# Folded keys laid out so that each bank's part of a row starts on a multiple of 64 bytes

### What does this kernel compute?

```python
Qh = (Q @ W_Q).reshape(B, Lq, H, D_K).transpose(0, 2, 1, 3)
Kh = (K @ W_K).reshape(B, Lk, H, D_K).transpose(0, 2, 1, 3)
Vh = (V @ W_V).reshape(B, Lk, H, D_V).transpose(0, 2, 1, 3)
scores = jnp.einsum('bhqd,bhkd->bhqk', Qh, Kh) / jnp.sqrt(jnp.float32(D_K))
scores = scores + jnp.triu(jnp.full((Lq, Lk), NEG_INF, jnp.float32), k=1)
attn = jax.nn.softmax(scores, axis=-1)
ctx = jnp.einsum('bhqk,bhkd->bhqd', attn, Vh)
out = ctx.transpose(0, 2, 1, 3).reshape(B, Lq, H * D_V) @ W_O
x = Q + out
mu, var = mean(x), mean(square(x - mu))          # over the last axis
return (x - mu) * rsqrt(var + LN_EPS) * ln_gamma + ln_beta
```

### What was edited?

The three banks' parts of a row of folded keys begin at columns 0, 320 and 784 in place of 0, 308 and 770, and a row has 1248 columns in place of 1232. In bytes the parts began at 0, 1232 and 3080 of a row of 4928, and begin at 0, 1280 and 3136 of a row of 4992. The 12, 2 and 2 columns between them are not used. `A_PARTS` grows from 4928 to 4992 columns, and what lies behind it in `a_room`, among them the raw weights of the prologue, moves by 256 bytes; the room itself grows by 512 bytes. The matmuls have the same number and the same columns as before. The line that defines the view `a`, which nothing uses, goes.

```diff
-        A_PARTS, W_PARTS = 2 * ND * HK, 2 * ND * H * DH
+        A_AT = [0, 320, 784]
+        A_PITCH = 1248
+        assert all(at % 16 == 0 for at in A_AT + [A_PITCH])
+        A_PARTS, W_PARTS = 2 * ND * A_PITCH, 2 * ND * H * DH
...
-        a_rows = a_room[:, :].rearrange("p (w n) -> p w n", n=HK)
+        a_rows = a_room[:, :].rearrange("p (w n) -> p w n", n=A_PITCH)
...
-        def bank_cols(s):
-            return HEADS[s][0] * LK, HEADS[s][1] * LK
+        def bank_width(s):
+            return (HEADS[s][1] - HEADS[s][0]) * LK
...
         def a_piece(b, part, c, s):
-            j0, j1 = PAIRS[s]
-            return a_rows[:, bass.ds(a_slot(b, part) * ND + c, 1), j0 * PW:j1 * PW].rearrange(
+            return a_rows[:, bass.ds(a_slot(b, part) * ND + c, 1), A_AT[s]:A_AT[s] + bank_width(s)].rearrange(
                 "p a (j n) -> p (a j) n", n=PW)
...
-                    last = nc.tensor.matmul(s_bank[s][:, 0:hi - lo], xt[par][:, st, c, :],
-                                            a_rows[:, bass.ds(a_slot(b, mv) * ND + c, 1), lo:hi].rearrange("p a n -> p (a n)"),
+                    last = nc.tensor.matmul(s_bank[s][:, 0:n_cols], xt[par][:, st, c, :],
+                                            a_rows[:, bass.ds(a_slot(b, mv) * ND + c, 1),
+                                                   A_AT[s]:A_AT[s] + n_cols].rearrange("p a n -> p (a n)"),
                                             start=(i == 0), stop=(i == len(pairs) - 1))
```

More of the change, by code:

```diff
@@ L92, in build @@
         vo_room = sb("vo_room", [P, 2 * NC * D], F32R)
-        a = a_room[:, :].rearrange("p (w c n) -> p w c n", w=4, c=ND)
-        a_rows = a_room[:, :].rearrange("p (w n) -> p w n", n=HK)
+        a_rows = a_room[:, :].rearrange("p (w n) -> p w n", n=A_PITCH)
         vo = vo_room[:, :].rearrange("p (c s n) -> p s c n", s=2, c=NC)
@@ L378, in scores_bank @@
             def scores_bank(n, par, s, b, first=False):
-                lo, hi = bank_cols(s)
+                n_cols = bank_width(s)
                 if first:
```

### What did one profiled run look like?

The page is one execution under the profiler, slowest core; times in us unless marked ns, Lnnn a source line. Parts: engine busy times, 40 slices in busy tenths (PEclk is TensorE's granted clock), DMA queues, the critical chain, the costliest instruction groups (busy, mean ns, idle before and its releaser), DMA issues.

```text
span 304.5 us, 7366 instructions
## 1 busy us (share of the span) xinstructions
PE 296.4 (97%) x1924; PEld 270.4 (89%) x1924; DVE 218.6 (72%) x574; ACT 249.2 (82%) x1227; POOL 215.4 (71%) x331
## 2 busy tenths in 40 slices
PE   7999999999999999999999999999999999999992
PEld 8999898999999988999999998999999989999982
DVE  3777897776666996666666976666668976666684
ACT  4999798988887798888887788899885987878770
POOL 1678733988887547888885777988885576666754
PEclk9999999999999999999999999999999999999999
DMA  7950000111111011111111101111111111111000
GB/s 213 343 176 3 3 0 24 58 43 52 53 52 41 29 55 55 54 52 52 53 52 52 53 22 54 50 38 49 52 52 54 53 53 54 52 51 31 25 31 34
DMA packets 18764, 17.67 MB, mean 58 GB/s; under 512 B 1840, under 2 KB 18736, under 8 KB 18736
## 3 DMA queue, kind: packets, MB, share of 16 engines
q1 hardware_dynamic: 18736, 17.36, 18.6%
HBM read 13.16 MB, written 4.19 MB: 57 GB/s over the span
## 4 chain that ended last, share of the span: by engine, by line
PE 91%; ACT 3%; DVE 2%; issue 1%; POOL 1%; POOLq 0%; DVEq 0%
PE o_bank L419 35%; PE s_bank L388 33%; PE t_bank L407 11%; PE s_bank L299 2%; PE t_bank L299 2%; PE s_bank L305 1%; PE t_bank L328 1%; PE t_bank L375 1%; ACT probs L510 1%; PE o_bank L299 1%; ACT vo_all L494 1%; PE s_bank L328 1%; PE o_bank L375 1%; DVE neg_max L721 1%; PE o_bank L328 1%
## 5 line engine op out<-in xcount | busy, mean ns | idle before, releaser
L510 ACT ACTIVATE probs<-s_bank,neg_max 128x77 f32<-128x77 f32 x512 | 160.1, 348 | 40.6 <-DVE neg_max L721 40.4
L896 POOL TENSOR_TENSOR probs<-probs,inv_sum 128x462 f32<-128x462 f32 (+1 forms) x94 | 85.6, 923 | 54.5 <-DVE inv_sum L726 54.5
L388 PE MATMUL s_bank<-a_room,xt 128*128 128x462 f32 (+1 forms) x576 | 121.1, 355 | 0.0
L510 ACT ACTIVATION_READ_ACCUMULATOR probs<-s_bank,neg_max 128x1 f32 x512 | 116.9, 228 | 0.0
L419 PE MATMUL o_bank<-vo_room,pt 128*128 128x256 f32 (+1 forms) x640 | 115.9, 335 | 0.1
L419 PEld LDWEIGHTS o_bank<-vo_room,pt 128*128 128x128 f32 x640 | 101.3, 188 | 15.0 <-ACT pt L518 0.5
L388 PEld LDWEIGHTS s_bank<-a_room,xt 128*128 128x128 f32 x576 | 94.7, 189 | 5.8 <-issue 0.2
L721 DVE TENSOR_REDUCE neg_max<-s_bank 128x6 f32<-128x462 f32 (+1 forms) x96 | 55.4, 577 | 12.6 <-PE s_bank L388 12.0
L726 DVE RECIPROCAL inv_sum<-exp_sum 128x6 f32<-128x6 f32 (+1 forms) x96 | 17.4, 181 | 52.6 <-ACT probs L510 52.6
L659 DVE TENSOR_TENSOR pt<-t_bank,pt 128x512 fp32r<-128x512 f32 (+1 forms) x96 | 51.6, 593 | 0.0
L518 ACT ACTIVATE pt<-t_bank 128x512 fp32r<-128x512 f32 (+1 forms) x96 | 44.1, 547 | 1.1 <-PE t_bank L407 1.1
(11 more groups left out here) (95 smaller groups left out, 252.0 us busy)
## 6 DMA issues: line engine op xcount, KB each, us to landing
xt_raw<-in_x_t_dram SPq DMA_DIRECT2D x32, 128.0 KB, 2.0
x_res<-in_x_dram SPq DMA_DIRECT2D x32, 128.0 KB, 2.0
out_dram<-o_tile SPq DMA_DIRECT2D x32, 128.0 KB, 1.7
raw_k<-in_L_xattn_W_K_dram SPq DMA_DIRECT2D x4, 256.0 KB, 4.7
raw_q<-in_W_Q_t_dram SPq DMA_DIRECT2D x4, 256.0 KB, 6.3
raw_v<-in_L_xattn_W_V_dram SPq DMA_DIRECT2D x4, 256.0 KB, 6.8
raw_o<-in_L_xattn_W_O_dram SPq DMA_DIRECT2D x4, 256.0 KB, 7.3
ctx_raw<-in_ctx_t_dram SPq DMA_DIRECT2D x1, 308.0 KB, 3.1
```

The costliest lines, as they stand in the source:

```text
L388: last = nc.tensor.matmul(s_bank[s][:, 0:hi - lo], xt[par][:, st, c, :], a_rows[:, bass.ds(a_slot(b, mv) * ND + c, 1), lo:hi].rearrange("p ...
L510: last = nc.scalar.activation(probs[par][:, h * LK:(h + 1) * LK], s_bank[s][:, (h - h0) * LK:(h - h0 + 1) * LK], ACT.Exp, bias=neg_max[:, ...
L896: nc.gpsimd.tensor_tensor(view, view, inv_sum[:, par, h0:h1].unsqueeze(2).to_broadcast([P, h1 - h0, LK]), ALU.mult).then_inc(scaled, 1)
```

### How long did it take before?

| what | before |
|---|---|
| median of 3 runs | 306.0 us (305.9 to 306.1) |
| profiled execution, its own time | 306.46 us |
| its span, 7366 instructions | 304.5 us |
| mean granted TensorE clock | 0.998 |
| TensorE matmul busy | 296.4 us (97%) |
| ScalarE busy | 249.2 us (82%) |
| VectorE busy | 218.6 us (72%) |
| GpSimd busy | 215.4 us (71%) |
| TensorE's share of the chain that ended last | 91% |
| of it the mix, L419 | 35% |
| of it the scores, L388 | 33% |
| of it the transposes of the probabilities, L407 | 11% |

### What happened to the run time?

Change in run time: +0.43%.

The changed kernel takes 307.56 us (median of 9 runs, 306.63 to 308.21), the kernel before 306.07 us in 9 runs beside it. The ratio is 1.0043, with a 95% interval of 1.0032 to 1.0054: slower by 1.3 us, between 1.0 and 1.7. The profiled execution took 307.8 us, its span is 305.9 us where before's was 304.5, with the same 7366 instructions, the same granted clock of 0.998, and TensorE at 97% of the span again.

A forecast was written before the change was run, and what follows sets the result against it. The prediction took TensorE to bound the kernel, about 7.9 us per tile over 32 tiles. Its one term, at most 0.5 us from the score matmuls and probably none, left 305.9 us, between 304.8 and 306.6 us.

The forecast's parts named there:

- TensorE bounds the kernel, tile after tile: Mid run, the chain that ended last is TensorE alone: about 7.9 us per tile, 32 tiles.
- a start off the 64-byte boundary costs the score matmuls little or nothing: 384 score matmuls of 462 columns change; at most 1.3 ns each, 0.5 us, and probably none of it.
- The rival priced at 3.9 us: Score matmuls: the whole 10 ns is a start-address price on the path, 384 times; ends at 302.1 us; faster by over 0.2%, chance 0.22.
- The 10 ns: Score matmuls of 462 columns: mean 380 ns against 370 on the aligned mixes' line, the most alignment could be charged with.
- the typical score matmul of 462 columns lies 1 or 2 ns above that line: Median over all score matmuls, 371 ns, put within 1 or 2 ns of the aligned mixes' line, 370 ns at 462 columns.
- the rest of the 10 ns sits in a few long ones behind the transposes: The score matmuls' excess sits in a few long ones, up to 457 ns, most likely the first after the transposes.
- GpSimd's writes are no matter: The 24 low parts GpSimd writes into this room take 23.6 us in all, off the chain; saving there moves nothing.
- it alters only where the moving operand of the score matmuls starts: Moving keys within SBUF removes no instruction or column; 12 of 18 score matmuls per tile change, 384 in all.
- a term for the score matmuls alone: The only saving counted: at most 384 times 1.3 ns, 0.5 us, on the score matmuls of 462 columns.
- a ruler for the cost of a column: Mixes read aligned rows: from 256 to 512 columns they grow from 278 to 392 ns, 0.445 ns a column.

### Why was the prediction wrong?

The prediction said no measurable change, 305.9 us in a range of 304.8 to 306.6. The time was 307.56 us, a ratio of 1.0043 (1.0032 to 1.0054), slower and outside the range.

The main cause of the outcome: with the folded keys in rows of another length and the banks at other starts, the mixes, which read no keys, follow the score matmuls at a slower pace. They take 3486 ns per tile from start to start in place of 3447, and the chain of waits has 3.49 us for each where it alternated between 3.42 and 3.47. A tile grows by 30 ns, from 7937 to 7967 (the scores give 6 ns back and the transposes 3), which over 32 tiles is 0.95 us of the 1.3 us that the ratio stands for. The chain over the steady part, 236.59 us before and 237.54 after, says 0.95 us too. The other 0.3 us aren't explained; single executions of the changed kernel lie between 306.63 and 308.21 us. In the two that were profiled one further difference, 0.46 us in the prologue, is a matter of the execution and not of the layout: TensorE's granted clock of 1.00 began at 6.36 us in one and at 7.36 us in the other.

Point by point:

- That TensorE bounds the kernel, tile after tile, was right. The chain is TensorE alone in the steady part in both kernels, which is why a longer mix reaches the end.
- That a start off the 64-byte boundary costs the score matmuls little or nothing was right. Their mean duration went from 380 to 379 ns, and all 18 of a tile from 3453 to 3447 ns. The rival priced at 3.9 us, that a start off the boundary costs 10 ns, falls with that. The 10 ns are what 462 columns take above the line through the mixes' aligned operands (278 ns for 256 columns and 392 for 512, so 370 for 462), and 379 ns is still 9 above it. In rows of one length bank 1's six matmuls are even slower on the boundary (1262 ns) than off it (1251 ns).
- That the typical score matmul of 462 columns lies 1 or 2 ns above that line was a misreading. The 371 ns are the median over both shapes; the 384 of 462 columns alone have a median of 373 ns, 3 ns above the line, and 372 ns after the change. That the rest of the 10 ns sits in a few long ones behind the transposes was right: 31 of the 384 take 454 or 457 ns, and with the transposes moved behind all scores one is left.
- That GpSimd's writes are no matter was right: 996 ns each before, 989 after, off the chain in both.
- The step that failed is the one that limited the account: "it alters only where the moving operand of the score matmuls starts", and so its sum holds a term for the score matmuls alone. The missing term is what the change does to the matmuls behind them, 39 ns per mix. The prediction read the mixes' rows only as a ruler for the cost of a column, and took their own time as given. The sign that it isn't stood in the same chain, one tile on: the same 20 matmuls took 3.42 us in one tile, the one that was read, and 3.47 us in the next. The instructions are equal in both tiles, and which of the two buffers a mix uses doesn't decide it, as the short mixes pass from the odd tiles to the even ones with the last batch. So something outside the mix was setting its pace.

What rules out the other explanations: with 512 unused bytes behind the old room, which put the mixes' operands where the change puts them, the kernel took 306.46 us beside 306.39 and kept its alternation. With the banks at their old starts and only the row longer, so that nothing was brought onto the boundary, it took 307.44 us beside 306.35 (ratio 1.0035, 1.0021 to 1.0049), about as slow as the change. The writes of the next batch's keys end by 224.2 us, and behind them the mixes still take 3450 ns before and 3486 after. That leaves the instructions that read the keys, the score matmuls: it is the arrangement of the keys' addresses, not the boundary and not the shift, and it acts through them. With the transposes moved to stand directly ahead of the mixes, the two layouts' mixes took 3578 and 3576 ns on average, so in that order the influence is gone; whether the transposes end it, or the interval of some 335 ns with which each mix then opens, wasn't separated.

What stays open is why. The intervals fall into few patterns (226, 229, 232 in turn, or 233 throughout, for 512 columns; 113 or 118 ns for 256), and the one that a mix falls into depends on how the matmuls ahead of it went. No run here shows what makes it so. Nor did the runs give a rule by which the pattern could be told from the addresses: six new arrangements gave tiles of 7946 to 7979 ns, all slower than the old one's 7937.

The Trainium skill, page "SBUF — State Buffer", section "SBUF: two separate sides", says that TensorE never waits on another engine for SBUF, as only the port pair of GpSimd and VectorE is shared. Nothing here speaks against it: in the steady part the chain is TensorE alone, and the difference of 39 ns in a mix is between TensorE's own successive matmuls. The same page's section "Operand start alignment" lets a float32 operand start at any multiple of 4 bytes. The traces agree as far as they go: starts at columns 308, 770, 784 and 786 all ran, and with the banks on the 64-byte boundary the scores of a tile took 3447 ns in place of 3453.

### What carries over to other kernels?

In a stretch where one engine is busy without a gap, the pace of instructions that a change doesn't touch isn't a constant: before summing up, look whether equal groups (the same 20 matmuls in successive tiles) take equal time. If they don't, a small change of what stands ahead of them may move them all, here by 1 to 2% of a mix. Align for a reason that the trace shows; to judge a re-layout that is worth a few tenths of a per cent, time two or three neighbouring layouts, because the one in use may be a lucky draw. And to split such a change, pad the old layout by the same number of bytes: that tells whether a shift of what lies behind matters.

### What did the runs show of the hardware?

- Float32r matmuls of the same shape have several steady spacings. From start to start 512 columns take 226, 229 and 232 ns in turn or 233 ns throughout, and 256 columns take 113 or 118 ns for a whole pass of ten.
- The spacing is carried into a group from the matmuls ahead of it. Moving the data that those read, by as little as 8 bytes (bank 2 at column 784 in place of 786), lengthens the first three matmuls of the next group from 688 to 705 ns in each tile, though the group reads nothing that moved.
- The modelled durations hide it: means of 392 and 393 ns, and of 278 and 279 ns, stand for mixes 39 ns apart. Intervals between starts, or pieces of the chain, show it.
- The time at which TensorE's clock rises varies from one execution to the next: the trace's record of a granted clock of 1.00 begins between 4.63 and 7.55 us over ten traces, whatever the layout. Matmuls of 308 columns take 460 ns ahead of it and about 305 ns behind it; the twelve of the keys' projection take 1.70 to 2.56 us together, and what follows shifts by that.
